# Spreading the expert weights with bf16 operands of 24 rows instead of fp32r operands of 128 rows

**Profiler page.** One profiled execution on the slowest core, in us unless ns is written; L12 is line 12 of the kernel. 1 busy time (PEld: TensorE's weight loads), 2 busy tenths in 40 slices (PEclk: granted clock), 3 DMA queues, 4 the chain that ended last, 5 costly groups with the idle time before them and its releaser, 6 DMA issues.

```text
span 1856.2 us, 81900 instructions
## 1 busy us (share of the span) xinstructions
PE 1725.2 (93%) x35719; PEld 1425.5 (77%) x35719; DVE 1462.5 (79%) x3391; ACT 1077.9 (58%) x2355; POOL 600.1 (32%) x474
## 2 busy tenths in 40 slices
PE   6999999999999999999999999999789999999996
PEld 5788887878878788887878888878667777777775
DVE  4878887888888778787887888788768787878786
ACT  5665555656656655665566566555455656565553
POOL 2322222232223223222322322232234444444444
PEclk9999999999999999999999999999989999999999
DMA  7000000000000000000000000000000000000000
GB/s 211 4 10 9 4 9 4 10 4 9 10 4 9 4 9 4 9 9 4 9 4 9 4 10 9 4 9 3 3 12 13 22 20 16 24 12 24 13 17 12
DMA packets 28657, 26.99 MB, mean 15 GB/s; under 512 B 1928, under 2 KB 23696, under 8 KB 28304
## 3 DMA queue, kind: packets, MB, share of 16 engines
q1 hardware_dynamic: 28304, 21.77, 3.9%
HBM read 13.38 MB, written 4.19 MB: 9 GB/s over the span
## 4 chain that ended last, share of the span: by engine, by line
PE 77%; DVE 11%; issue 6%; ACT 4%; DMA 0%; POOL 0%; DVEq 0%; SPq 0%; POOLq 0%; ACTq 0%
PE bank L527 11%; PE bank L529 10%; PE bank L528 10%; PE bank L660 8%; PE bank L615 7%; PE bank L670 5%; PE bank L646 5%; PE bank L618 5%; PE bank L567 5%; PE bank L577 4%; PE bank L634 3%; PE bank L603 3%; ACT v_sb L979 2%; DVE v_sb L1531 2%; DVE s_sb L1528 1%
## 5 line engine op out<-in xcount | busy, mean ns | idle before, releaser
L458 POOL TENSOR_TENSOR rn_sb<-ss_sb,expo 128x8 f32<-128x8 f32 x128 | 213.4, 1668 | 783.2 <-DVE ss_sb L1287 783.2
L1242 DVE TENSOR_TENSOR qq_sb<-qq_sb,tot_sb 128x512 f32<-128x512 f32 (+1 forms) x384 | 264.2, 688 | 189.5 <-PE bank L615 150.1
L1242 DVE TENSOR_TENSOR k_sb<-k_sb,tot_sb 128x512 f32<-128x512 f32 (+1 forms) x384 | 322.8, 841 | 4.7 <-PE bank L618 4.5
L1004 ACT ACTIVATE at_sb<-diag_sb 32x256 f32<-32x256 f32 x256 | 106.0, 414 | 171.6 <-DVE diag_sb L1254 166.9
L979 ACT ACTIVATE v_sb<-bank,rn_sb 128x128 f32<-128x128 f32 x512 | 139.1, 382 | 82.0 <-PE bank L529 78.5
L615 PEld LDWEIGHTS bank<-qq_sb,k_sb 128*32 128x32 f32 x12288 | 128.6, 110 | 59.6 <-issue 44.9
L615 PE MATMUL bank<-qq_sb,k_sb 128*32 128x16 f32 x12288 | 149.7, 185 | 23.2 <-issue 21.6
L968 ACT ACTIVATE a_sb<-bank 128x512 f32<-128x512 f32 x128 | 76.3, 597 | 154.1 <-PE bank L529 145.7
L660 PE MATMUL bank<-v_sb,at_sb 128*128 128x128 f32 x1024 | 151.6, 291 | 4.4 <-DVE res L1294 2.5
L495 POOL TENSOR_TENSOR wq_lo<-v_sb,wq_hi 128x512 fp32r<-128x512 f32 x80 | 104.7, 1308 | 138.0 <-ACT wq_hi L1127 138.0
L1120 ACT ACTIVATE sq_sb<-bank 128x512 f32<-128x512 f32 x160 | 95.4, 597 | 86.2 <-PE bank L529 85.7
(11 more groups left out here) (203 smaller groups left out, 4366.2 us busy)
## 6 DMA issues: line engine op xcount, KB each, us to landing
x_nat<-in_L_attn_x_dram SPq DMA_DIRECT2D x16, 256.0 KB, 3.5
x_nat<-x_all SPq DMA_DIRECT2D x16, 256.0 KB, 2.4
out_dram<-k_sb SPq DMA_DIRECT2D x16, 256.0 KB, 2.3
ew_raw<-in_L_ffn_exp_w_dram SPq DMA_DIRECT2D x3, 512.0 KB, 5.0
qq_sb<-in_L_attn_Wq_dram SPq DMA_DIRECT2D x1, 512.0 KB, 4.1
qq_sb<-in_L_attn_Wk_dram SPq DMA_DIRECT2D x1, 512.0 KB, 6.4
k_sb<-in_L_attn_Wg_dram SPq DMA_DIRECT2D x1, 512.0 KB, 7.2
k_sb<-in_L_attn_Wv_dram SPq DMA_DIRECT2D x1, 512.0 KB
```

What stands on the lines that cost most here:

```text
L458: nc.gpsimd.tensor_tensor(rn_sb[par][:, i, :, :].rearrange("p h c -> p (h c)"), ss_sb[:, i * G:(i + 1) * G], expo[:, 0:G], ALU.pow).then_i ...
L1242: return nc.vector.tensor_tensor(view, view, by, ALU.mult)
```

**Starting point.**

| what | value |
|---|---|
| median of 3 runs | 1857.44 us (1855.26 to 1857.98) |
| time of the profiled execution | 1857.98 us, its span 1856.2 us |
| TensorE matmuls, loads | busy 1725.2 us (93%), 1425.5 us (77%) |
| VectorE, ScalarE, GpSimd | busy 1462.5, 1077.9, 600.1 us |
| TensorE matmuls from 1365 to 1830 us | busy 434.08 of 465 us, granted clock 1.00 |
| VectorE in that stretch | busy 371.81 us |
| spread matmuls (L846) | 128, of 0.39 us in the records |
| ScalarE copies L1133 (two) and L1135, once | 0.61 us each, started at 1352.96, 1353.48 and 1354.00 |
| `spread` setup on GpSimd (L441, L444) | 1326.96 to 1331.88 us |
| constants on GpSimd at the start | done at 5.07 us; first used by VectorE at 11.79, by TensorE at 17.57 |

**Computes.**

```python
scores = softmax(xt @ gate_w.T)
topv, topi = top_k(scores, 4)
topv = topv / sum(topv)
combine = zeros((t, 8)).at[arange(t)[:, None], topi].set(topv)
g = silu(einsum('td,edh->eth', xt, exp_w1))
u = einsum('td,edh->eth', xt, exp_w3)
yexp = einsum('eth,ehd->etd', g * u, exp_w2)
routed = einsum('te,etd->td', combine, yexp)
shared = silu(xt @ sh_w1) * (xt @ sh_w3) @ sh_w2
```

**Change tried.**

`spread` becomes a tensor of its own, bf16, 24 rows by 8 experts by 128 columns, set up with the other constants at the start of the kernel; `comb_t` becomes bf16 with 24 rows. The setup late in the attention stage, the copies to fp32r, the zero rows of `comb_t` and the semaphores for them go. The spread matmul now has a bf16 stationary operand of 24 rows and a bf16 moving operand of 24 rows and 512 columns.

```diff
--- before.py
+++ after.py
@@ -100,6 +100,7 @@
         ew_raw = sb("ew_raw", [128, 3, NE * FH])
         ew1_raw, ew3_raw, ew2_raw = (ew_raw[:, i, :] for i in range(3))
         PARTS = 3
+        spread = sb("spread", [PARTS * E, E, 128], bf16)
         eye_bf = sb("eye_bf", [128, 128], bf16)
         gate_rows = sb("gate_rows", [E, D])
         gate_t = sb("gate_t", [128, C])
@@ -164,9 +165,7 @@
         comb = sb("comb", [128, NC, E])
         comb_rest = sb("comb_rest", [128, NC, E])
         comb_parts = sb("comb_parts", [128, NC, PARTS, E], bf16)
-        comb_t = sb("comb_t", [128, T], f32r)
-        spread_raw = tot_sb[0][:, :].rearrange("p (e i) -> p e i", e=E)
-        spread = [wvo[e // 4][:, T + e % 4 * 128:T + e % 4 * 128 + 128] for e in range(E)]
+        comb_t = sb("comb_t", [PARTS * E, T], bf16)
         lg = sb("lg", [128, NC, E])
         lmax = sb("lmax", [128, NC])
         ex = sb("ex", [128, NC, E])
@@ -206,8 +205,6 @@
         ident_done = sem("ident_done")
         const_pool = sem("const_pool")
         const_dve = sem("const_dve")
-        spread_pool = sem("spread_pool")
-        spread_done = sem("spread_done")
         fold_pe = sem("fold_pe")
         fold_sb = sem("fold_sb")
         fold_bias = sem("fold_bias")
@@ -415,7 +412,8 @@
             nc.gpsimd.memset(earlier[:, :, :], 1.0).then_inc(const_pool, 1)
             nc.gpsimd.memset(expo[:, :], -0.5).then_inc(const_pool, 1)
             nc.gpsimd.memset(gate_t[:, :], 0.0).then_inc(const_pool, 1)
-            pool.wait_ge(const_pool, 5)
+            nc.gpsimd.memset(spread[:, :, :], 0.0).then_inc(const_pool, 1)
+            pool.wait_ge(const_pool, 6)
 
             nc.gpsimd.affine_select(out=earlier[:, :, :], in_=earlier[:, :, :], compare_op=ALU.is_ge, fill=0.0,
                                     base=-1, pattern=[[1, E], [-1, E]], channel_multiplier=0).then_inc(const_pool, 1)
@@ -425,24 +423,16 @@
                 nc.gpsimd.affine_select(out=view, in_=view, compare_op=ALU.is_ge, fill=0.0,
                                         base=0, pattern=[[-2 * m, 64 // m], [0, m]], channel_multiplier=1).then_inc(const_pool, 1)
 
-            pool.wait_ge(const_pool, 10)
+            for i in range(PARTS):
+                pool.wait_ge(const_pool, 11 + i)
+                nc.gpsimd.affine_select(out=spread[:, :, :], in_=spread[:, :, :], compare_op=ALU.not_equal, fill=1.0,
+                                        base=-i * E, pattern=[[-1, E], [0, 128]], channel_multiplier=1).then_inc(const_pool, 1)
             for i, m in enumerate((2, 4, 8, 16)):
                 view = mask_half[:, i, :].rearrange("p (n m) -> p n m", m=m)
                 nc.gpsimd.affine_select(out=view, in_=view, compare_op=ALU.is_ge, fill=0.0,
                                         base=m - 1, pattern=[[2 * m, 64 // m], [0, m]], channel_multiplier=-1).then_inc(const_pool, 1)
 
-        CONST_POOL = 14
-
-        def spread_setup(pool):
-
-            pool.wait_ge(k_up, (B * NP - 1) * 6)
-            pool.wait_ge(q_up, (B * NP - 1) * 6)
-            pool.wait_ge(s_done, (B * NP - 1) * HP * (NC - 1))
-            nc.gpsimd.memset(spread_raw, 0.0).then_inc(spread_pool, 1)
-            for i in range(PARTS):
-                pool.wait_ge(spread_pool, 1 + i)
-                nc.gpsimd.affine_select(out=spread_raw, in_=spread_raw, compare_op=ALU.not_equal, fill=1.0,
-                                        base=-i * E, pattern=[[-1, E], [0, 128]], channel_multiplier=1).then_inc(spread_pool, 1)
+        CONST_POOL = 18
 
         @block.gpsimd
         def _(pool):
@@ -485,7 +475,6 @@
             for b in range(1, B - 1):
                 body(b)
             body(B - 1, last=True)
-            spread_setup(pool)
             ln_rstd(B - 1)
 
             def low_gc(n, par, e):
@@ -838,12 +827,11 @@
             def spread_weights(n, e):
 
                 if e == NS:
-                    pe.wait_ge(spread_done, 2)
                     pe.wait_ge(a_ct, n + 1)
                     await_count(pe, v_gu, n * NE)
                 else:
                     pe.wait_ge(v_gu, n * NE + e)
-                nc.tensor.matmul(cb_ps[:, :], spread[expert(e)], comb_t[:, :], start=True, stop=True).then_inc(f_cb, 1)
+                nc.tensor.matmul(cb_ps[:, :], spread[:, expert(e), :], comb_t[:, :], start=True, stop=True).then_inc(f_cb, 1)
 
             def down(n, par, e):
 
@@ -1126,19 +1114,9 @@
                 await_count(act, f_down, k - 3)
                 nc.scalar.activation(gc_part[0][(par * NE + e) % 4], gc[(par * NE + e) % 4], ACT.Copy).then_inc(a_gc, 1)
 
-            def spread_to_f32r():
-
-                act.wait_ge(spread_pool, PARTS + 1)
-                for i in range(2):
-                    nc.scalar.activation(wvo[i][:, T:2 * T], tot_sb[0][:, i * T:(i + 1) * T],
-                                         ACT.Copy).then_inc(spread_done, 1)
-                nc.scalar.activation(comb_t[:, :], ident[:, 0:1].to_broadcast([128, T]), ACT.Copy, scale=0.0).then_inc(spread_done, 1)
-
             def take_weights_t(n):
                 act.wait_ge(f_ct, n + 1)
-                if n == 0:
-                    act.wait_ge(spread_done, 3)
-                nc.scalar.activation(comb_t[0:PARTS * E, :], h0_ps[0:PARTS * E, :], ACT.Copy).then_inc(a_ct, 1)
+                nc.scalar.activation(comb_t[:, :], h0_ps[0:PARTS * E, :], ACT.Copy).then_inc(a_ct, 1)
 
             def take_r(n):
                 act.wait_ge(f_down, (n + 1) * NE)
@@ -1184,7 +1162,6 @@
             head_x(0)
             head_z(0)
             head_xt(0, 0)
-            spread_to_f32r()
             exp_logits(0)
             ffn(0, first=True)
             for i in range(1, B // 2 - 1):
```

**Outcome.** Slower: a run takes 0.63% more time than it did.

The changed kernel takes 1868.03 us (median of 7 runs, 1863.16 to 1871.16), the kernel before 1855.26 us in the same session (1851.09 to 1857.98). The ratio is 1.0063 with a 95% interval of 1.0045 to 1.0082: slower by 0.6%, about 12 us. The forecast was slower by 26 us.

What follows compares the result with a forecast made beforehand. TensorE was taken to set the pace in the expert stage, with 512-column matmuls every 0.23 us. Sum: +45 (exposed loads) -18 (waits) -1 (copies) = +26 us, so 1883 us, range 1856 to 1908.

Steps and rivals of the forecast that it cites:

- a load can't slip under a matmul of another kind: Expert stage, TensorE: loads between bf16 24-row and fp32r 128-row matmuls are exposed, about 0.35 us per spread matmul, 45 us.
- an fp32r load that came late behind four bf16 matmuls: Behind the four bf16 matmuls of L822: the fp32r load starts at 1604.04, 0.15 us late, read as exposed.
- a load with 8 rows ahead of which the load path stood idle: Ahead of L697, with 8 rows: load path idle 0.17 us with no releaser, read as an exposed load.
- The loss per spread matmul: Expert stage: about 0.17 us lost ahead and 0.15 to 0.2 behind, 0.35 in all, times 128 is 45 us.
- the places where it isn't paid: TensorE waits 19.3 us for VectorE before L846 in 30 places, and later waits shrink: 18 us taken off.
- That waits take up a part of what is added: Expert stage: TensorE is empty in its VectorE waits and later waits shrink; part of the 18 us taken off.
- The copies that are gone: Ahead of the first logits: dropping three ScalarE copies gives back 1 us at most, once.
- The longer constant setup ends before anyone needs it: Constant setup on GpSimd: grows longer, but ends before anyone needs it; no cost in the sum.
- The other side, that the loads still slip under the matmuls: Expert stage: only savings left, about 0.05 us at 30 waits plus 1 us, 1854 us; chance of over 0.2% faster 0.12.

**Why the direction was right and the size wrong.**

**The cause of the slowdown is the number of rows.** The spread matmul now works on 24 rows of the array, its neighbours on 128, and across that switch no weight load ran under a matmul: the next start came after 0.32 us instead of 0.23. With fp32r operands cut to 24 rows, and nothing else changed, the kernel took 1884.38 us against 1862.66; with bf16 operands on all 128 rows, the unused ones zero, 1861.24 us. The changed kernel took 1872.8 us beside them. TensorE paces the expert stage, so what it loses there counts, as far as its waits for VectorE don't take it up.

**Two switches, in type and in row count, were taken for one cause; only one was.** The prediction said that a load can't slip under a matmul of another kind. It leaned on two places of the kernel before: an fp32r load that came late behind four bf16 matmuls, and a load with 8 rows ahead of which the load path stood idle. The second was the right evidence. The first says nothing of the type: with bf16 on 128 rows the fp32r load behind the spread matmul starts together with it (both at 1609.82 us). The weights of the four small matmuls are also only 24 columns wide, and the kernel before has the same delay where nothing but the columns of the weights goes from 128 to fewer, on all 128 rows and with no bf16. Here the last pass of a product (L529) is followed by a matmul with weights of 32 columns, 0.32 us later:

```profile
36.22 0.40 PE L529 MATMUL bank<-xT_hi,wk_lo 128*128 128x512 f32 x1
36.54 0.32 PE L567 MATMUL bank<-ones_wide,sq_sb 128*32 128x1 f32 x18
```

Here it is followed by a transpose with weights of 128 columns, 0.23 us later:

```profile
1599.63 0.39 PE L529 MATMUL bank<-wq_hi,ew_lo 128*128 128x512 f32 x1
1599.86 0.60 PE L800 MATMUL bank<-ident,x_nat 128*128 128x128 f32 x4
```

All 63 places of the first kind in which TensorE waited for no other engine took 0.32 to 0.33 us. So a change of columns delays the next load as a change of rows does. That is read from the trace; no run changed the columns alone.

**The loss per spread matmul and the places where it isn't paid were mis-sized.** This is the step that failed. The forecast took 0.17 us lost ahead of each of 128 spread matmuls and 0.15 to 0.2 behind, 0.35 in all, which is 45 us, and took off 18 us for the places where TensorE waits for VectorE and for later waits that shrink. That leaves 27 us, where the expert stage grew by 11.4 us.

- A spread matmul loses 0.28 us, not 0.35 (three starts take 0.97 us instead of 0.69), which is 35.8 us for 128. The part behind is 0.19 us and was sized rightly; the part ahead is 0.09 us. The 0.17 us was the idle time of the load path ahead of the load with 8 rows, and that isn't what the matmuls lose: its matmul started 0.20 us behind the one ahead, and matmuls of that shape follow each other every 0.11 us where nothing holds them.

```profile
18.55 0.27 PE L696 MATMUL bank<-ident,qq_sb 128*128 128x128 f32 x1
18.75 0.22 PE L697 MATMUL bank<-ident,gate_rows 8*128 8x8 f32 x1
```

- What is to be taken off is 23 us, not 18. In 30 of the 128 places TensorE had waited for VectorE before, and there the loads were exposed already: summed over the two traces and apart from the waits themselves, the three starts grew by 1.4 us in these 30 places and by 26.5 us in the other 98. That is 27.9 us and not 35.8, so 7.9 go off. And the waits for VectorE fell from 28.0 to 13.1 us, which is 14.9 more.

By these numbers the sum is 35.8 - 7.9 - 14.9 = 13.0 us. By the trace the expert stage grew by 11.4 us, and the kernel took 0.63% (0.45 to 0.82%) longer. Of the 14 us by which the forecast's 27 lie above that, the loss per matmul accounts for 9 and the part taken off for 5. With fp32r weights on 24 rows a spread matmul loses 0.39 us (1.08 instead of 0.69); bf16 takes 0.11 of that back.

**That waits take up a part of what is added was right.** An experiment without any switch, one more fp32r matmul of 0.23 us behind each spread matmul, added 29 us of work and took 1876.42 us against 1862.66; its waits fell from 28.0 to 13.7 us. So this holds by itself, whatever the cause of the added time.

**The copies that are gone gave 0.9 us at most, as forecast.** From the first gate activation of the expert stage to the exponential of its logits the ScalarE timelines show 5.00 us before and 4.09 after; the three copies are gone from between. Before:

```profile
1350.92 0.69 ACT L1103 ACTIVATE qq_sb<-bank,swf_b 128x512 f32<-128x512 f32 x1 [5.01 <-PE bank L529]
...
1355.92 0.23 ACT L1114 ACTIVATE ex<-lg 128x32 f32<-128x32 f32 x1
```

After:

```profile
1354.74 0.69 ACT L1091 ACTIVATE qq_sb<-bank,swf_b 128x512 f32<-128x512 f32 x1 [4.99 <-PE bank L518]
...
1358.83 0.23 ACT L1102 ACTIVATE ex<-lg 128x32 f32<-128x32 f32 x1 [0.66 <-DVE lg L1452]
```

It is 0.9 us once, against a loss in every sequence; whether the kernel ends earlier by it was not tested.

**"The longer constant setup ends before anyone needs it" was not quite true.** It ended at 12.08 us instead of 5.07, and VectorE waited 0.72 us for it. TensorE came to its first use of the constants at 16.39 us, right behind its last pass and without a wait, so no cost shows there. (Before, it came there later, at 17.57 us. That isn't shown to be a gain of the change: up to 17.05 us the 512-column matmuls of that profile were still 0.43 us apart, those of the changed kernel 0.23 from 12.47 us on.)

```profile
4.80 4.33 POOL L428 TENSOR_SCALAR_AFFINE_SELECT spread<-spread 24x1024 bf16<-24x1024 bf16 x3
9.10 2.98 POOL L432 TENSOR_SCALAR_AFFINE_SELECT mask_half<-mask_half 128x64 f32<-128x64 f32 x4
```

**The other side, that the loads still slip under the matmuls,** is what bf16 on 128 rows does. For that case the forecast was 1854 us (its terms, 1.5 and 1 us off 1857.44, give 1855). It came out as no measurable gain: 0.9992 of the kernel before, 0.9973 to 1.0011.

**What to carry to other kernels.**

In a stream of matmuls on all 128 rows a matmul with a short contraction (here 24 rows) isn't cheaper, it is dearer: its own load and that of its neighbour weren't hidden. Where its operands can be padded with zero rows, padding is worth trying: here it cost nothing that could be measured (0.23 us from start to start, as before) and was worth 0.5 to 0.6% against the 24 rows. Before sizing such a loss, count the places where the engine waits anyway: the loss isn't paid there in full, and waits further on shrink, here by half of what was added. And size it by the distance between matmul starts: idle time of the load path overstates it (0.17 us against 0.09 here).

**What was new about the hardware.**

- A weight load ran under the matmul ahead of it when both used 128 rows, and across a change of type, fp32r to bf16 and back (0.69 us for three steps). Between 24 and 128 rows, in either direction, the load started 0.32 us (ahead) and 0.32 to 0.42 us (behind) after the start of the matmul before it. From weights of 128 columns to weights of 32, on 128 rows, the trace of the kernel before shows the same 0.32 us. Whether 32, 64 or 96 rows behave like 24 wasn't tried.
- The Trainium skill, in the page TensorE: Matmul & The Clock Gate, section The mechanism, says in its list of what overlaps that a load overlaps with matmuls in flight only when the row group differs (its first paragraph also lets a load into the background weight buffer run ahead). The traces do not bear out the "only": loads on the same 128 rows overlapped (0.23 us from start to start), and 24 rows against 128, which share rows, did not (0.32).
- The same page, in Why this matters for your kernels, has a single matmul with 32 rows take the same time as one with 128. The trace agrees for the matmul itself (0.385 us in the record with 24 rows, 0.389 with 128, both bf16); the steps ahead of it and behind it pay 0.28 us.
- The stream of 512 columns takes 0.23 us in fp32r and in bf16. An exposed load of 24 rows costs 0.11 us less in bf16 than in fp32r (three starts take 0.97 against 1.08 us).
- Constants on GpSimd: the selects on four small masks took 2.98 us in the changed kernel and 1.23 us before, at another time of the start. Why was not looked into.
